# A fused attention and expert layer on eight cores: the first and the last down projection as one four-pass matmul, the down weights loaded at the head, the fold cut in two, and new orders on every engine

## The chip, the cores and the metric

The kernel runs on the eight cores of one Trainium2 chip. The cores exchange nothing while it runs: each owns two quarters of one of the four sequences, 512 of the 4096 tokens. A core has a matrix engine (TensorE, PE in the rows), VectorE (DVE), ScalarE (ACT), GpSimd (POOL), and SyncE (SP), which here only issues DMAs. The metric is the device time of one execution, in microseconds, on the slowest core. Lower is better.

## The reference, cut to what matters

```python
xn = layernorm(x)                                   # x: 4 x 1024 x 128
q, k, v = split(xn @ w_qkv + b_qkv)                 # 16 heads of 8
# heads 0 to 3 see all earlier keys, heads 4 to 15 only the last 32
s = concat(attend(q, k, v, mask)) @ w_out + b_out
cw = top-4 weights of 16 experts (sigmoid gate, 2 of 4 groups)
act = silu(xn @ Wg) * (xn @ Wu)                     # 16 experts of 64, one shared of 128
y = sum_e(act_e * cw_e) @ Wd + shared
out = x + s * silu(xn + y)
```

Two experts are put side by side into one 128-row tile, so the expert part is nine tiles: tile 0 is the shared expert, tiles 1 to 8 hold two routed experts each. A tile `n` goes through a gate and an up projection, a silu, a product ("times"), a product with the routing weights ("weigh", not for tile 0), and a down projection that adds into one PSUM bank, `y`.

## The kernel before, in words

Each core holds 512 own tokens, 512 other tokens of its sequence, and 64 tokens of halo for the local heads. There are no loops over tiles at run time. Five tables, `PE`, `SCALAR`, `VECTOR`, `POOL` and `SYNC` (lines 123 to 167), list the steps of each engine by name, and each engine walks its own table from first to last (lines 442, 544, 845, 1065, 1222). An entry such as `up.2.gate@1` is a step with the PSUM bank that it fills. An engine's queue is strictly in the order of its table, so a step that waits holds up all behind it. What a step waits for are semaphores: a bank that was filled or emptied (`full`, `taken`, `fill`, lines 391 to 404 and 522), a DMA that landed, an operand that is ready.

The stages, by the names that the prediction uses:

- Head. `x` and the weights are loaded, the tokens normalised and transposed (`xT`), and meanwhile TensorE runs matmuls on zeros (`idle`). Then come `q`, `k.0` (own keys), `k.1` (other tokens' keys, tile `ko`) and `k.2` (the halo's keys, tile `kh`).
- Planes. Queries and keys are split into two f16 parts and written to DRAM by SyncE (`q_planes`, `k_planes`, `o_planes`, lines 474 to 483), and read back in another layout as `q_strips`, `k_strips` and `o_strips` (lines 488 to 496). TensorE fills the time with gate and up projections (`up`, three matmuls each, line 826). `vn` projects values, `v` spreads them over blocks.
- Maxima. `max` and `gmax` compute scores once for the row maxima alone. The first `max` step waits for `k_strips` (line 633).
- Local heads: `score`, exponentials on ScalarE (line 951), `pv`, then `norm` (line 960) copies the sums out of PSUM and frees the bank.
- Global heads: `gtop` on VectorE, `qfull` on TensorE and ScalarE, `gscore`, exponentials, `gpv`, `sums`, `fold` (line 787), `ctx`.
- Expert part: `down` (line 827). The activations `hid` and the down weights are split into a high and a low part each. For a tile, ScalarE copies `hid` rounded into `hid_hi` (`hhi`, line 982), VectorE subtracts for `hid_lo` (`hlo`, line 1174), and TensorE does three matmuls (lines 838 to 840). The weights are split once, `dhi` on ScalarE and `dlo` on VectorE (line 1167). There are four buffers for the halves (`NHALF`).
- End: `proj` with the output weights, `z`, `tz`, `out`.

The routing runs on VectorE in six pieces, `route.0` to `route.5`; its result goes through DRAM too (`cwT`, `wrow`).

Of the kernel before, what the change touches and what calls it, by code (L numbers as in the profile page):

```python
# [13 lines left out]
F32 = mybir.dt.float32  # L14
# [109 lines left out]
idle.13.1.512@0 idle.11.1.512@1 idle.20.1.512@2 idle.15.1.512@3 idle.16.1.512@4 idle.9.2.512@5 idle.10.2.512@6  # L124
idle.19.1.512@7 idle.0.8.512@0 idle.2.2.512@1 idle.17.1.512@2 xT.0@3 idle.21.1.512@4 idle.14.1.512@5
idle.12.1.512@6 idle.22.1.512@7 idle.7.2.512@0 idle.18.1.512@1 q@2 k.0@4 gate@5 vn.0@6 xT.1@7 xT.2@0
up.2.gate@1 k.2@3 k.1@2 up.3.gate@5 up.4.gate@4 up.0.gate@6 up.1.gate@0 v.1@3 up.2.up@7 up.3.up@1 up.4.up@5
v.0@6 up.5.gate@4 up.5.up@2 up.0.up@3 cwT@0 vn.2@1 up.8.gate@7 max.2.0@5 gmax.own.0.0@0,3 max.2.1@4 max.1.1@7
up.6.gate@6 up.7.gate@2 gmax.own.1.0@1,3 max.0.1@0 max.1.0@4 gmax.own.1.2@6,7 gmax.x.0.0@5,1 gmax.full.0.2@3,2
max.0.0@0 vn.1@4 up.1.up@7 up.6.up@6 score.2.0@0 score.1.0@5 gmax.full.1.2@1,3 gmax.full.0.0@7,0 score.0.0@2  # L130
score.0.1@4 gmax.own.0.2@6,5 gmax.full.1.0@1,0 gmax.x.0.2@2,7 v.4@4 v.3@3 score.1.1@6 v.2@2 score.2.1@7
up.7.up@5 up.8.up@1 qfull.1@6 qfull.0@0 vbias@7 gscore.0.0@4,2 gscore.0.2@3,6 pv.2@7 pv.0@0 pv.1@1
gscore.1.2@2,3 down.6@7 down.5 down.4 gscore.1.0@0,4 gscore.3.2@5,3 gscore.3.0@6,2 down.0 gpv.0@4 gpv.1 down.8
down.1 down.7 down.2 gscore.4.2@0,1 gscore.2.0@2,3 gscore.2.2@6,4 gpv.3@5 down.3 gscore.4.0@1,2 fold.0@6 gpv.2
gpv.4 projl.0@4 fold.1@3 projg.0 projl.1@1 projg.1
# [3 lines left out]
ident small k32 repeat wqkhi xh.0 k16 xT.0 q whi.2 whi.3 k.0 whi.4 gate whi.1 vnh.0 xh.1 xh.2 whi.0 xT.2 k.2  # L139
xT.1 silu.2 silu.3 silu.0 silu.4 whi.5 k.1 identb whi.8 mask.win_max silu.1 mask.late cwT silu.5 vnh.2 silu.8  # L140
whi.6 hhi.0 whi.7 wglobal silu.6 mask.win_score silu.7 ones score.2.0 vg score.1.0 score.0.0 score.0.1 hhi.4
dhi score.1.1 hhi.5 hhi.6 score.2.1 qfull.1 qfull.0 gscore.0.1 gscore.0.2 norm.2 norm.0 gscore.0.0 gscore.1.3
gscore.0.3 gscore.1.2 hhi.8 hhi.7 gscore.1.1 gscore.1.0 hhi.1 hhi.2 norm.1 gscore.3.1 gscore.3.3 gscore.3.0
sums.0 gscore.3.2 hhi.3 gscore.4.3 gscore.2.0 gscore.2.2 gscore.2.3 gscore.2.1 gscore.4.0 gscore.4.1
gscore.4.2 tz.1 sums.1 tz.0
# [3 lines left out]
set.idle stats.0 ln.0 stats.1 xl.0 ln.1 q k.0 vnl.0 xl.2 xl.1 k.2 route.0 route.1 route.2 route.3 k.1 v.1  # L149
route.4 route.5 times.3 times.2 times.4 times.0 qx v.0 times.5 vnl.2 gmax.own.0.1 gmax.own.0.0 max.2.1 max.1.1  # L150
max.2.0 gmax.own.1.0 gmax.own.1.1 max.0.1 max.1.0 gmax.own.1.3 gmax.own.1.2 max.0.0 gmax.x.0.0 gmax.x.0.1
gmax.full.0.2 times.1 gmax.full.0.3 times.6 gmax.full.1.2 gmax.full.0.1 gmax.full.0.0 gmax.full.1.3
gmax.own.0.2 gmax.x.0.2 gmax.x.0.3 gmax.own.0.3 gmax.full.1.0 gmax.full.1.1 gtop v.4 v.2 v.3 vbias times.8
hlo.0 dlo hlo.6 hlo.5 times.7 hlo.4 hlo.8 hlo.1 hlo.2 hlo.7 lctx.1 hlo.3 lctx.0 z.0 z.1 ctx.0 z2.1 z2.0 ctx.1
# [4 lines left out]
set.vg set.local_ends set.low set.gtop set.half set.wglobal pow.0 wqklo pow.1 wlo.2 wlo.3 wlo.4 wlo.1 wlo.0  # L159
wlo.5 wlo.8 wlo.6 wlo.7 maxd.2.1 maxd.2.0 maxd.1.1 maxd.0.1 maxd.1.0 weigh.2 maxd.0.0 weigh.1 weigh.4 weigh.3  # L160
weigh.5 weigh.6 weigh.8 weigh.7
# [3 lines left out]
x.0 x.1 halo wqkv up.0 up.1 planes up.2 wout q k.0 k.2 qstrips kstrips down k.1 cwT ostrips wrows xres out.0  # L165
# [5 lines left out]
def tiles_of(step, bank):  # L171

    kind = step[0]
    if kind in ("vbias", "xT", "q", "k", "gate", "cwT", "vn", "v", "max", "score", "qfull", "fold", "up"):
        return [(step, bank[0], 1)]
    if kind == "projl":
        return [(("proj", step[1]), bank[0], 1)]
    if kind == "gmax":
        return [(("gmax", step[1], step[2], step[3] + i), b, 1) for i, b in enumerate(bank)]
# [29 lines left out]
def bank_of(tile):  # L209
    return PLACE[tile][0]  # L210
# [20 lines left out]

def half_of(n):

    return (nth(PE, ("down", n)) - 1) % NHALF


def build(nc, x, xT_res, w_qkv, w_out, small, w_up, w_down, c32, c16, c_planes, out):
    with ExitStack() as ctx:
# [147 lines left out]
        hi_by_scalar, hi_by_pool, hlo_ready, half_used = sem("hi_by_scalar"), sem("hi_by_pool"), sem("hlo_ready"), sem("half_used")  # L386
# [134 lines left out]
        def _(pe):  # L521
# [22 lines left out]
            for s, at in PE:  # L544
# [242 lines left out]
                elif kind == "fold":  # L787


# [3 lines left out]
                    taken(pe, ("gacc", 0))  # L793
                    ps = fill(s)
                    for last, weights, of in ((False, const32("fold_x")[:, 2 * BLK * u:2 * BLK * (u + 1)], sums[0][:, 0:PIECE]),
                                              (True, const32("fold"), sums[0][:, PIECE:2 * PIECE] if u == 0 else sums[1][:])):
                        if last:
                            taken(pe, ("gacc", u))
                        for part in range(2):
# [568 lines left out]
```

## Time and profile before

| | us |
|---|---|
| median of 3 runs | 79.38 (78.63 to 80.45) |
| profiled execution, its own time | 79.09 |
| its span on the slowest core | 77.2 |
| spans of the eight cores | 73.4 to 77.2 |
| TensorE busy | 70.0 (91%) |
| VectorE busy | 56.8 (74%) |
| ScalarE busy | 49.7 (64%) |
| GpSimd busy | 26.7 (35%) |

The span runs from the first to the last instruction of a core; the execution's own time is 1.9 us longer. All rows below are of this one execution, and where no core is named, of its slowest core, core 1. Busy time of TensorE contains the pipeline's overlap, so where matmuls follow one another without a gap the distance from start to start is the price of one.

### The profile page before, as it was taken

The numbers are of one execution on the slowest core, as the hardware profiler recorded it, in microseconds if no ns is written. First come the engines' busy times: TensorE is split into PE (matmuls) and PEld (weight loads), VectorE is DVE, ScalarE is ACT, GpSimd is POOL, SyncE is SP. The second block draws the span as 40 slices with busy tenths as digits, with TensorE's granted clock in tenths as the row PEclk, the third lists the DMA queues.
The fourth block names the chain that finished last, engine by engine and source line by source line (L and its number), as shares of the span: only waits on it lengthen the run. The fifth ranks groups of instructions, "written<-read, shape, count | busy, mean of one in ns | idle before, by whom it ended". The sixth has DMA issues, their size and how long they took to land.

```text
span 77.2 us, 2579 instructions; the slowest of 8 cores (73.4 to 77.2 us)
## 1 busy us (share of the span) xinstructions
PE 70.0 (91%) x1010; PEld 45.2 (59%) x1010; DVE 56.8 (74%) x150; ACT 49.7 (64%) x108; POOL 26.7 (35%) x38
## 2 busy tenths in 40 slices
PE   3999999999999819999999998999899999999930
PEld 1333549878887414845755464779666486456920
DVE  1063986987797994909999999949983596895760
ACT  0630329999994694089806494768999999995000
POOL 6905332691070042360956995008034000000000
PEclk9999999999999999569999999999999999999995
DMA  0889997185089871495595670000000000000011
GB/s 0 238 168 236 294 256 242 41 301 135 8 243 190 215 264 45 130 232 121 152 213 102 191 159 16 8 0 8 0 0 0 8 0 0 4 0 8 0 68 68
DMA packets 6395, 8.43 MB, mean 109 GB/s; under 512 B 1280, under 2 KB 4160, under 8 KB 6384
## 3 DMA queue, kind: packets, MB, share of 16 engines
q1 hardware_dynamic: 5808, 7.77, 37.4%
q10 hardware_dynamic: 576, 0.50, 2.7%
q8 instruction: 8, 0.13, 0.8%
q14 instruction: 3, 0.02, 0.2%
HBM read 7.04 MB, written 1.54 MB: 111 GB/s over the span
## 4 chain that ended last, share of the span: by engine, by line
PE 58%; DMA 19%; DVE 13%; issue 3%; POOL 1%; DVEq 1%; SPq 0%; ACT 0%; ACTq 0%
PE bank L540 40%; DMA k_strips<-k_planes 9%; DMA xin<-in_x 5%; DMA k_planes<-kh 5%; PE bank L533 4%; PE bank L537 4%; PE bank L534 3%; DVE down_lo L997 3%; PE bank L603 3%; DVE st L1074 2%; DVE hid_lo L997 2%; POOL y L1236 1%; DVE sT L1003 1%; DVE xin L1000 1%; PE bank L584 1%
## 5 line engine op out<-in xcount | busy, mean ns | idle before, releaser
L951 ACT ACTIVATE prob<-bank 128x512 f32<-128x512 f32 (+1 forms) x26 | 13.3, 577 | 5.1 <-PE bank L540 5.0
L1267 POOL TENSOR_TENSOR hid<-hid,wrow 128x512 f32<-128x512 f32 x8 | 10.6, 1345 | 9.8 <-DVE hid L997 9.8
L540 PE MATMUL bank<-idle 128*128 128x512 bf16 x28 | 9.2, 501 | 1.2 <-DVE idle L422 1.2
L1243 POOL TENSOR_TENSOR up_lo<-up_w,up_hi 128x256 fp32r<-128x256 f32 x9 | 6.4, 732 | 11.0 <-ACT up_hi L904 8.7
L997 DVE TENSOR_TENSOR hid_lo<-hid,hid_hi 128x512 fp32r<-128x512 f32 x9 | 5.9, 684 | 3.3 <-ACT hid_hi L982 3.3
L533 PE MATMUL bank<-xh,up_hi 128*128 128x512 f32 x18 | 8.1, 449 | 0.2 <-DVE hid L997 0.2
L537 PE MATMUL bank<-xl,up_hi 128*128 128x512 f32 x18 | 7.6, 422 | 0.0
L534 PE MATMUL bank<-xh,up_lo 128*128 128x512 f32 x18 | 7.6, 421 | 0.0
L985 ACT ACTIVATE hid<-bank 128x512 f32<-128x512 f32 x9 | 5.0, 594 | 3.6 <-PE bank L537 3.6
L540 PEld LDWEIGHTS bank<-idle 128*128 128x128 bf16 x28 | 3.4, 125 | 6.2 <-issue 3.8
L1150 DVE TENSOR_REDUCE mx_own<-bank 128x3 f32<-128x384 f32 x8 | 4.2, 550 | 3.1 <-PE bank L540 3.1
L540 PE MATMUL bank<-k_strips,q_strips 32*32 32x64 f16 (+3 forms) x240 | 4.6, 198 | 1.6 <-DMA k_strips<-k_planes 1.6
L997 DVE TENSOR_TENSOR hid<-hid,bank 128x512 f32<-128x512 f32 x9 | 5.8, 677 | 0.0
L982 ACT ACTIVATE hid_hi<-hid 128x512 fp32r<-128x512 f32 x9 | 5.5, 632 | 0.2 <-POOL hid L1267 0.2
L1250 POOL TENSOR_TENSOR maxd<-mxp,k 128x256 f16<-128x256 f32 x6 | 3.6, 614 | 5.3 <-DVE mxp L1134 5.3
L1148 DVE TENSOR_REDUCE mx_full<-bank 128x1 f32<-128x512 f32 x8 | 5.1, 681 | 0.0
L540 PEld LDWEIGHTS bank<-k_strips,q_strips 32*32 32x32 f16 (+1 forms) x240 | 2.8, 93 | 3.9 <-issue 3.9
L540 PE MATMUL bank<-prob,vg 128*32 128x256 f32 (+1 forms) x80 | 4.7, 361 | 0.0
L1074 DVE BATCH_NORM_STATS2 st<-xin 128x6 f32<-128x128 f32 x9 | 1.9, 277 | 3.4 <-DMA xin<-in_x 3.4
L540 PE MATMUL bank<-hid_hi,down_hi 128*128 128x512 f32 x9 | 4.1, 450 | 0.3 <-DVE hid_lo L997 0.3
L533 PEld LDWEIGHTS bank<-xh,up_hi 128*128 128x128 f32 x18 | 3.6, 201 | 1.1 <-issue 0.4
L537 PEld LDWEIGHTS bank<-xl,up_hi 128*128 128x128 f32 x18 | 3.7, 204 | 0.9
(168 smaller groups left out, 158.6 us busy)
## 6 DMA issues: line engine op xcount, KB each, us to landing
wrow<-cw_rows SPq DMA_DIRECT2D x8, 256.0 KB, 5.1
up_w<-in_w_up SPq DMA_DIRECT2D x3, 384.0 KB, 7.8
k_strips<-k_planes SPq DMA_DIRECT2D x1, 576.0 KB, 7.3
down_w<-in_w_down SPq DMA_DIRECT2D x1, 576.0 KB, 8.2
xin<-in_x SPq DMA_DIRECT2D x2, 256.0 KB, 4.0
q_strips<-q_planes SPq DMA_DIRECT2D x1, 512.0 KB, 5.9
k<-in_c ACTq DMA_DIRECT2D x1, 304.0 KB, 6.4
q_planes<-qk SPq DMA_DIRECT2D x1, 256.0 KB, 2.5
```

The source lines that it names most:

```text
L533: pe.matmul(ps, w_hi, x_hi, start=True, stop=False)
L534: pe.matmul(ps, w_lo, x_hi, start=False, stop=False)
L537: return pe.matmul(ps, w_hi, x_lo, start=False, stop=True)
L540: return pe.matmul(ps, w, m, start=start, stop=stop, skip_group_check=True)
L951: freed(s, act.activation(prob_of(s)[:, 0:cols], full(act, s)[:, 0:cols], ACT.Exp, scale=Q_SCALE))
L982: act.activation(hid_hi[:, half_of(n), :], hid[:, n, :], ACT.Copy).then_inc(hi_by_scalar, 1)
L985: freed(("up", n, "gate"), act.activation(hid[:, n, :], full(act, ("up", n, "gate"))[:], ACT.Silu))
L997: return dve.tensor_tensor(out_, a, b_, op)
L1148: ins = dve.tensor_reduce(mx_full[:, i, h:h + 1], ps[:], AX_X, ALU.max)
L1150: ins = dve.tensor_reduce(mx_own[:, i, h, :], ps[:, 0:3 * P].rearrange("p (a k) -> p a k", k=P), AX_X, ALU.max)
L1243: pool.tensor_tensor(up_lo[:, t], up_w[:, t], up_hi[:, t].bitcast(F32), ALU.subtract).then_inc(lo_ready, 1)
L1267: pool.tensor_tensor(hid[:, n, :], hid[:, n, :], wrow[:, TILES[n], :], ALU.mult).then_inc(hid_ready, 1)
```

## The change: what it does

1. The down projections of tile 0 and of tile 6 take `hid` and `down_w` as they are, in f32, in one matmul each (four passes over the array, as the change is named). Their `hhi` and `hlo` steps are gone. The other seven tiles are split as before. Tile 0 is now the first down projection on TensorE and tile 6 the last; before, tile 6 was the first and tile 0 the fourth.
2. The load of `down_w` moves from behind `k_strips` to the head, in front of the writes of `q` and `k`. The load of `wout` moves in front of the up weights, `xres` in front of the `wrow` loads, and the two writes of `k.1` in front of `k_strips`.
3. `fold` is cut into `foldx` (the part that needs the early sums alone) and `fold`.
4. All five tables are in a new order. The number of matmuls on zeros goes from 28 to 27.

```diff
 PE = steps("""
-... cwT@0 vn.2@1 up.8.gate@7 max.2.0@5 gmax.own.0.0@0,3 max.2.1@4 ...
+... up.2.up@0 vn.1@2 v.1@7 cwT@6 vn.2@3 v.0@1 up.8.up@0 up.7.gate@6 max.1.1@4 max.2.1@2 ...
-... gscore.0.0@4,2 gscore.0.2@3,6 pv.2@7 pv.0@0 pv.1@1 gscore.1.2@2,3 down.6@7 down.5 down.4 ...
+... qfull.0@2 qfull.1@6 pv.1@3 gscore.1.2@0,4 gscore.0.0@1,2 gscore.0.2@7,6 down.0@5 up.6.up@3 down.5 ...
 SCALAR = steps("""
+... score.1.1 norm.2 qfull.0 qfull.1 norm.0 norm.1 gscore.0.1 gscore.0.3 gscore.1.2 ...
...
+def halved(n):
+
+    return any((("hhi", n), ()) in engine for engine in (SCALAR, POOL))
+
+
+def half_turn(n):
+
+    return [s for s, _ in PE if s[0] == "down" and halved(s[1])].index(("down", n))
+
+
 def half_of(n):
 
-    return (nth(PE, ("down", n)) - 1) % NHALF
+    return half_turn(n) % NHALF
...
-                elif kind == "fold":
+                elif kind == "foldx":
...
+                elif kind == "fold":
+                    u = s[1]
+                    taken(pe, ("gacc", u))
...
                 elif kind == "down":
                     n = s[1]
-                    if lead:
-                        pe.wait_ge(dhi_ready, 1)
-                        pe.wait_ge(dlo_ready, 1)
-                    pe.wait_ge(hlo_ready, nth(VECTOR, ("hlo", n)))
-                    first = ("y",) not in opened
+                    first, last = nth(PE, s) == 1, nth(PE, s) == NUP
                     if first:
-                        opened.add(("y",))
                         fill(("y",))
-                    y, t, last = banks[bank_of(("y",))][:], TILES[n], nth(PE, s) == NUP
-                    over(y, down_hi[:, t, :], hid_hi[:, half_of(n), :], start=first)
-                    over(y, down_lo[:, t, :], hid_hi[:, half_of(n), :])
-                    over(y, down_hi[:, t, :], hid_lo[:, half_of(n), :], stop=last).then_inc(half_used, 1)
+                    y, t = banks[bank_of(("y",))][:], TILES[n]
+                    if not halved(n):
+                        if "down weights" not in opened:
+                            opened.add("down weights")
+                            pe.wait_ge(down_loaded, 16)
+                        if n == 0:
+                            taken(pe, ("up", 0, "up"))
+                        else:
+                            pe.wait_ge(hid_ready, nth(POOL, ("weigh", n)))
+                        ins = pe.matmul(y, down_w[:, t, :], hid[:, n, :], start=first, stop=last, skip_group_check=True)
+                    else:
+                        if "down halves" not in opened:
+                            opened.add("down halves")
+                            pe.wait_ge(dhi_ready, 1)
+                            pe.wait_ge(dlo_ready, 1)
...
+                        over(y, down_hi[:, t, :], hid_hi[:, half_of(n), :], start=first)
+                        over(y, down_lo[:, t, :], hid_hi[:, half_of(n), :])
+                        ins = over(y, down_hi[:, t, :], hid_lo[:, half_of(n), :], stop=last)
```

Three places of the new orders follow, as the built programs have them.

TensorE, ahead of the first `max` step. Before, from the transposes of the routing weights (`cw`) on:

```order
L590 MATMUL bank<-k,cw 16x128 x4
L603 MATMUL bank<-wqkv,xT 64x96
L533 MATMUL bank<-xh,up_hi 128x512
L534 MATMUL bank<-xh,up_lo 128x512
L537 MATMUL bank<-xl,up_hi 128x512
L540 MATMUL bank<-max_win,identb 128x512
L540 MATMUL bank<-k_strips,q_strips 32x32 x8
```

And with the change, from a step earlier on:

```order
L616 MATMUL bank<-wqkv,xT 128x32 x4
L626 MATMUL bank<-vn_hi,repeat 128x384
L627 MATMUL bank<-vn_lo,repeat 128x384
L603 MATMUL bank<-k,cw 16x128 x4
L616 MATMUL bank<-wqkv,xT 64x96
L626 MATMUL bank<-vn_hi,repeat 128x384
L627 MATMUL bank<-vn_lo,repeat 128x384
L546 MATMUL bank<-xh,up_hi 128x512
L547 MATMUL bank<-xh,up_lo 128x512
L550 MATMUL bank<-xl,up_hi 128x512
```

A second `up` step and then the first `max` follow. `vn.1` (the first row, on the other tokens) stood behind the maxima before and now stands ahead of them; of the `v` steps (`vn_hi,repeat`) two stood ahead of the maxima and now three do. The number of `up` steps ahead of them is twelve in both.

SyncE, around the planes. Before:

```order
L482 DMA k_planes<-kh 128x64
L483 DMA k_planes<-kh 128x2x64
L488 DMA q_strips<-q_planes 128x4x512
L492 DMA k_strips<-k_planes 128x4x576
L456 DMA down_w<-in_w_down 128x1152
L482 DMA o_planes<-ko 32x512
L483 DMA o_planes<-ko 32x1024
```

With the change:

```order
L467 DMA up_w<-in_w_up 128x768
L469 DMA down_w<-in_w_down 128x1152
L487 DMA q_planes<-qk 128x1024
L488 DMA q_planes<-qk 128x512
L495 DMA k_planes<-qk 128x512
L496 DMA k_planes<-qk 128x2x512
L495 DMA k_planes<-kh 128x64
L496 DMA k_planes<-kh 128x2x64
L501 DMA q_strips<-q_planes 128x4x512
L495 DMA o_planes<-ko 32x512
L496 DMA o_planes<-ko 32x1024
L505 DMA k_strips<-k_planes 128x4x576
```

The load of `down_w` went from behind `k_strips` to ahead of the first write of `q`, and the two writes of `ko` from behind `k_strips` to ahead of it.

VectorE, around the halo's keys (`kh`). Before:

```order
L997 TENSOR_TENSOR vn_lo<-bank,vn_hi 128x384
L997 TENSOR_TENSOR xl<-bank,xh 128x64
L997 TENSOR_TENSOR xl<-bank,xh 128x512
L1003 SCALAR_TENSOR_TENSOR kh<-bank,ksmall,kh 128x64
L1000 TENSOR_SCALAR sc<-th 128x64
```

With the change:

```order
L1029 TENSOR_TENSOR xl<-bank,xh 128x512
L1029 TENSOR_TENSOR xl<-bank,xh 128x64
L1032 TENSOR_SCALAR sc<-th 128x64
L1029 TENSOR_TENSOR sfc<-sc,ksmall 128x64
L1029 TENSOR_TENSOR two<-sfc 128x16x2
L1029 TENSOR_TENSOR two<-sfc 128x16x4
L1058 TENSOR_REDUCE gs<-two 128x16
L1035 SCALAR_TENSOR_TENSOR kh<-bank,ksmall,kh 128x64
L1032 TENSOR_SCALAR bs<-bank,ksmall 128x1
L1029 TENSOR_TENSOR vn_lo<-bank,vn_hi 128x384
L1035 SCALAR_TENSOR_TENSOR ko<-bank,ksmall,ko 32x512
```

The first routing piece (`sc` to `gs`) moved ahead of `kh`, and `vn_lo` behind it.

## Rows read from the trace of the kernel before

**Rows 1.** Spans and mean granted TensorE clock of cores, slowest and fastest.

```profile
core 1: 77.2 us, clock 0.965
core 2: 73.4 us, clock 0.998
```

**Rows 2.** Page, 40 slices of 1.93 us: TensorE busy, its clock, DMA rate.

```profile
PE   3999999999999819999999998999899999999930
PEclk9999999999999999569999999999999999999995
GB/s 0 238 168 236 294 256 242 41 301 135 8 243 190 215 264 45 130 232 121 152 213 102 191 159 16 8 0 8 0 0 0 8 0 0 4 0 8 0 68 68
```

**Rows 3.** The chain that ended last: start us, length us, what it was.

```profile
17.60 3.68 DMA k_planes<-kh
...
21.35 7.29 DMA k_strips<-k_planes
...
31.51 0.72 PE bank L533
...
33.95 0.43 PE bank L537
...
37.76 1.01 PE bank L603 x8
38.77 0.31 PE bank L533
...
40.01 0.23 PE bank L537
...
45.58 0.37 PE bank L613
45.95 0.17 PE bank L614
...
69.58 4.45 PE bank L540 x68
```

**Rows 4.** Timeline of TensorE: start us, us, instruction, count, idle before and releaser.

```profile
26.78 0.39 PE L540 MATMUL bank<-max_win,identb 128*128 128x512 bf16 x1
28.78 0.43 PE L540 MATMUL bank<-k_strips,q_strips 32*32 32x32 f16 x36 [1.61 <-DMA k_strips<-k_planes]
...
51.82 3.34 PE L540 MATMUL bank<-prob,vbd 128*64 128x32 f32 x108
...
56.04 0.47 PE L540 MATMUL bank<-hid_hi,down_hi 128*128 128x512 f32 x1 [0.28 <-DVE hid_lo L997]
...
70.37 0.70 PE L540 MATMUL bank<-ctxT,wout 128*128 128x256 f32 x2
```

**Rows 5.** DMA issues: transfer, queue, count, KB each, median us to landing.

```profile
down_w<-in_w_down SPq DMA_DIRECT2D x1, 576.0 KB, 8.2
...
q_planes<-qk SPq DMA_DIRECT2D x1, 128.0 KB, 2.9
...
o_planes<-ko SPq DMA_DIRECT2D x1, 64.0 KB, 7.1
```

**Rows 6.** Timeline of SyncE's queue.

```profile
18.18 2.27 SPq L488 DMA_DIRECT2D q_strips<-q_planes  x1
```

**Rows 7.** Timeline of VectorE, first and last instruction of the first routing piece.

```profile
17.51 0.28 DVE L1000 TENSOR_SCALAR sc<-th 128x64 f32<-128x64 f32 x1 [0.31 <-issue]
...
18.57 0.25 DVE L1026 TENSOR_REDUCE gs<-two 128x16 f32<-128x96 f32 x1
```

**Rows 8.** Timeline of ScalarE in the last third.

```profile
50.73 1.04 ACT L965 ACTIVATE q_full<-bank 128x256 f16<-128x256 f32 x2 [1.14 <-PE bank L540]
...
61.21 0.37 ACT L960 ACTIVATE ctxT<-bank 32x256 f32<-32x256 f32 x1
...
65.69 3.74 ACT L951 ACTIVATE prob<-bank 128x384 f32<-128x384 f32 x8
```

**Rows 9.** Page, groups of instructions: busy us, mean ns | idle before, releaser.

```profile
L982 ACT ACTIVATE hid_hi<-hid 128x512 fp32r<-128x512 f32 x9 | 5.5, 632 | 0.2 <-POOL hid L1267 0.2
```

More of the change, by code:

```diff
@@ L129 @@
[L129 to L133, printed above, removed]
@@ L141 @@
[L141 to L145, printed above, removed]
+ident small k32 repeat wqkhi xh.0 k16 xT.0 q whi.4 whi.1 k.0 whi.5 xh.1 whi.8 gate xh.2 vnh.0 xT.2 whi.2 k.2
@@ L146 @@
+sums.1 tz.0
 """)
 VECTOR = steps("""
[L149 to L153, printed above, removed]
@@ L154 @@
-hlo.0 dlo hlo.6 hlo.5 times.7 hlo.4 hlo.8 hlo.1 hlo.2 hlo.7 lctx.1 hlo.3 lctx.0 z.0 z.1 ctx.0 z2.1 z2.0 ctx.1
+set.idle stats.0 ln.0 stats.1 xl.0 ln.1 q k.0 xl.1 xl.2 route.0 k.2 vbias vnl.0 k.1 route.1 route.2 route.3
+route.4 v.3 route.5 times.4 times.2 times.1 qx v.0 times.8 max.1.1 max.2.1 max.2.0 vnl.2 max.0.0 times.5
+gmax.own.0.1 v.1 max.1.0 gmax.own.1.2 gmax.own.0.3 gmax.own.0.0 gmax.own.1.3 max.0.1 v.2 gmax.own.0.2
+gmax.own.1.1 gmax.own.1.0 gmax.full.1.3 gmax.full.1.2 gmax.full.0.1 gmax.full.0.2 gmax.full.0.3 v.4
@@ L158 @@
 POOL = steps("""
-set.vg set.local_ends set.low set.gtop set.half set.wglobal pow.0 wqklo pow.1 wlo.2 wlo.3 wlo.4 wlo.1 wlo.0
-wlo.5 wlo.8 wlo.6 wlo.7 maxd.2.1 maxd.2.0 maxd.1.1 maxd.0.1 maxd.1.0 weigh.2 maxd.0.0 weigh.1 weigh.4 weigh.3
-weigh.5 weigh.6 weigh.8 weigh.7
+set.low set.gtop set.half set.wglobal set.local_ends set.vg pow.0 wqklo pow.1 wlo.1 wlo.5 wlo.4 wlo.2 wlo.0
+wlo.8 wlo.7 wlo.6 wlo.3 maxd.2.0 maxd.1.1 maxd.0.0 maxd.2.1 maxd.1.0 maxd.0.1 weigh.1 weigh.2 weigh.4 weigh.5
+weigh.7 weigh.3 weigh.8 weigh.6
 """)
 SYNC = steps("""
-x.0 x.1 halo wqkv up.0 up.1 planes up.2 wout q k.0 k.2 qstrips kstrips down k.1 cwT ostrips wrows xres out.0
+x.0 x.1 halo wqkv wout up.0 up.1 planes up.2 down q k.0 k.2 qstrips k.1 kstrips cwT ostrips xres wrows out.0
 out.1
@@ L177, in tiles_of @@
         return [(("proj", step[1]), bank[0], 1)]
+    if kind == "foldx":
+        return [(("fold", step[1]), bank[0], 1)]
     if kind == "gmax":
@@ L978, in _ @@
                         act.wait_ge(hid_ready, nth(POOL, ("weigh", n)))
[L979 removed]
+                    used = half_turn(n) + 1 - NHALF
                     if used > 0:
@@ L1261, in _ @@
                     pool.tensor_copy(hid_hi[:, half_of(n), :], hid[:, n, :]).then_inc(hi_by_pool, 1)
+                elif kind == "dlo":
+                    pool.wait_ge(dhi_ready, 1)
+                    pool.tensor_tensor(down_lo[:], down_w[:], down_hi[:].bitcast(F32), ALU.subtract).then_inc(dlo_ready, 1)
+                elif kind == "hlo":
+                    n = s[1]
+                    if (("hhi", n), ()) in POOL:
+                        pool.drain()
+                    else:
+                        pool.wait_ge(hi_by_scalar, nth(SCALAR, ("hhi", n)))
+                    pool.tensor_tensor(hid_lo[:, half_of(n), :], hid[:, n, :], hid_hi[:, half_of(n), :].bitcast(F32), ALU.subtract).then_inc(lo_by_pool, 1)
                 elif kind == "weigh":
```

67 lines of the change are left out of this document (43 added, 24 removed).

## The prediction, as it was put on record

> **What bounds the kernel now.** I read the cores first. Core 1 spans 77.2 us and core 2 73.4 [rows 1], though both run the same program. The fast one was granted full clock nearly throughout (0.998), the slow one 0.965. The time is that of the slowest core, so part of the 3.8 us between them is a loss that is not in the program's order.
>
> The strips of the page tell where [rows 2]. TensorE is busy in nearly every slice; the hole is slice 14 (27.0 to 28.95 us, busy 1 tenth). Two slices later its clock reads 5 and 6 tenths, for some 3 us, and then full speed again. So the granted clock fell to its lower level (1.2 of 2.4 GHz) behind the one long idle stretch.
>
> The chain of waits names the hole's cause [rows 3]: the halo's keys are written to DRAM (3.68 us), `k_strips` is read back (issued at 21.35, 7.29 us), and then TensorE alone carries the chain to 74.03, when the last output projection ends. The timeline of TensorE says the same from its side [rows 4]: it stood at the first maximum at 26.78, and waited 1.61 us for `k_strips`. From 28.78 on it is TensorE's own queue, 45.25 us of it.
>
> So three things set the end: when `k_strips` lands, how much TensorE work stands behind it, and the clock.
>
> **The work moved ahead of the wait.** With the change TensorE does `vn.1` and one `v` step more before it asks for `k_strips`. They cost 1.01 us (the eight records at L603) and 0.37 + 0.17 us (L613, L614) [rows 3]: together 1.55 us, which leaves the stretch behind the wait. It fills the hole: TensorE now arrives at 26.78 + 1.55 = 28.33, and I take 28.5, since an `up` step may wait a little for a bank.
>
> **When `k_strips` lands.** Three edits pull at it.
>
> The routing piece ahead of `kh` on VectorE takes 1.31 us (17.51 to 18.82) [rows 7]; `vn_lo` leaves that place, so I take half of it: `kh` is written some 0.7 us later, and `k_strips`, which waits for that write, is issued near 22.0 in place of 21.35. Two writes of `ko` now stand ahead of it on SyncE. They can be issued while the write of `kh` is under way (3.68 us [rows 3]), so I count them at nothing. If that write were done sooner, they would cost their issue.
>
> The load of `down_w` (576 KB) used to be issued right behind `k_strips`, and the two were in flight together: `down_w` took 8.2 us to land [rows 5]. Without it `k_strips` should land faster than in 7.3 us. At the 190 to 264 GB/s of slices 12 to 14 [rows 2] its own 590 kB need 2.2 to 3.1 us, so it gets back up to that. I take 6.0 to 6.5 us: landing at 28.0 to 28.5, just when TensorE arrives. Bounds: 27 below, and above what rival B gives.
>
> But `down_w` now lies ahead of the writes of `q`. The head's loads run at 242 to 294 GB/s up to slice 6 and are over in slice 7 (41 GB/s) [rows 2]; another 590 kB at that rate take 2.0 to 2.4 us, to about 16. The writes of the planes start in slice 8 (from 15.4). I take 0.6 us of delay for them, inside the delay of `kh` that is counted above. The rows warn of more: a write of 128 KB into a nearly empty queue landed in 2.9 us, one of 64 KB issued behind `k_strips` and `down_w` in 7.1 [rows 5]. The Trainium skill has a rule on this (DMA: Bandwidth & Descriptors, "Queues, rings and completion order"): one engine's row of rings is consumed in order, so what is issued later on SyncE starts behind what is already there. The 7.1 us agree with it. By that rule this edit speaks against the change, and the result would be between the forecast and rival B; by the row on the loads alone it costs nothing.
>
> So the stretch behind the wait starts at 28.5 instead of 28.78: 0.28 us gained.
>
> **The clock.** The two `up` steps at the lower clock took from 31.51 to 34.38, 2.87 us; the same two at full clock from 38.77 to 40.24, 1.47 us [rows 3]. If the hole closes, as above, nothing lets the clock fall: 1.40 us gained on the slowest core. Lower bound nothing, if the hole stays.
>
> **The four-pass matmuls.** They cost TensorE more. Three matmuls of 512 columns take 3 x 0.23 = 0.70 us [rows 3]. For one of 512 columns in f32 there is no row. From below: four passes at 0.23, 0.92 us. From above: the output projection's 256 columns took 0.70 in two records [rows 4], twice that is 1.40. Nearest is L603, four f32 matmuls of 128 columns in 1.01 us [rows 3]. I take 1.0 us, 0.3 more for each, 0.6 for both (bounds 0.4 and 1.4).
>
> What they save elsewhere, I count at nothing on the path: two `hid_hi` copies at 0.63 us on ScalarE [rows 9] and two subtractions on VectorE. The new order also puts one `norm` (four copies at 0.38) ahead of `q_full`. ScalarE worked from 50.73 to 69.43 [rows 8] almost without a pause, and so bounded the last third together with TensorE. Some 2.8 us come off it there; but TensorE's own queue then still stands. Were TensorE to have slack, 1.3 of them would count. The wait of 0.28 us for the first `hid_lo` behind `dlo` [rows 4] goes, since `down.0` and `up.6` now stand ahead of it.
>
> **The new wait.** `up.6.up` fills bank 3, which `pv.1` held and which ScalarE frees at the end of `norm.1`. ScalarE comes there after two `q_full` copies (1.04) and eight copies of 0.38, 4.1 us [rows 8]. TensorE has in that time `pv.1` (a third of 3.34, 1.1 us [rows 4]), the four-pass matmul (1.0) and three pairs of `gscore`, which I leave at 1.3 by guess: a wait of 0.7 us (bounds 0 and 2.0). Queued behind it on TensorE are all the other down projections and the rest of `gscore`. `foldx`, and the loads of `wout` and `xres`, are worth nothing on the path: they fill or use time in which TensorE has other work.
>
> **The sum**, against the profiled execution's 79.09: start -0.28, work moved -1.55, clock -1.40, four-pass +0.6, `hid_lo` wait -0.28, new wait +0.7. That is -2.2, and 76.9 us. The median of the runs stands 0.3 above the profiled one, which would make 77.2; a core that no longer loses its clock should vary less, and I say 77.0.
>
> The fast cores say the same: core 2 had no loss of clock to give back, so it gains little or nothing from this, and with 73.4 + 1.9 = 75.3 it shows where the program would end if all cores kept their clock.
>
> **Rivals.**
>
> A, *the wait stays*. `kh` comes later still, and `ko`'s two writes do hold up `k_strips`, so that it lands 1.4 us behind TensorE's arrival, near 29.9. Then TensorE idles about as long as before and the clock falls again: 77.0 + 1.4 + 1.4 = 79.8, no change. For it: three edits delay the write and one speeds up the read. Against: the read had a large transfer beside it, which goes.
>
> B, *the down weights hold up the planes*, ending slower. If the writes of `q` and `k` wait until `down_w` is wholly through, `q_strips` is issued 2.3 us later (at 20.5 in place of 18.18 [rows 6]), its 2.27 us and `ko`'s writes follow, and `k_strips` is issued near 24.2 and lands after 7.3 us at 31.5. The start moves by 3.0 us against the forecast and the clock falls: 77.0 + 3.0 + 1.4 = 81.4. It decides from a landing of 31.1 on. For it: the 7.1 us in [rows 5]. Against: the queue was nearly idle in slice 7 [rows 2], so most of the load finds room.
>
> C, *the last third eats it*. The clock is won, but the four-pass matmul costs its upper bound (0.8 more in all) and the wait for bank 3 is 2.0 instead of 0.7: 77.0 + 0.8 + 1.3 = 79.1, no change. For it: TensorE has no slack in slices 29 to 37 [rows 2]. Against: nothing else waits for that bank.
>
> That the change does not do what it says would show as `hid_hi` copies for nine tiles instead of seven; the built order speaks against it.
>
> **Numbers.** Forecast 0.52 (its own range 75.2 to 78.0), A 0.18, B 0.09, C 0.14; 0.07 is left for a larger gain (under 75.2) and for what I do not see. The time is the forecast's, 77.0. The range 75.1 to 80.2 takes in the forecast, A and most of C, and leaves out B. A measurement of this kernel can tell 2% from no change, 1.6 us. Under 77.8 lie most of the forecast and the larger gain, 0.55; above 81.0 lie B and a little else, 0.11; between them 0.34.
>
> **What would show it.** `k_strips` landing at or before TensorE's arrival near 28.5, and no slice of the slowest core at half clock: right on the main step. Eight spans closer together than 73.4 to 77.2. The f32 matmul of the down projection at 0.9 to 1.4 us. A wait of TensorE for ScalarE's copy just before `up.6.up`. Wrong: `q_strips` issued after 20 us (B), or a gap of TensorE over 1 us ahead of the first maximum with half clock behind it (A); or all that in order and the last third longer than before (C).

## The result, and the profile after

The changed kernel took 82.81 us (82.27 to 83.56 in four runs), the kernel before 79.23 beside it: 1.047 times the time, 95% interval 1.039 to 1.056. It is slower, by 3.6 us, where 77.0 was forecast. A chip has executions in which some cores show a lower clock whatever the kernel; the ratios with an interval, here and below, leave these out, the medians don't.

The spans and clocks of the cores, which answer to [rows 1]:

```profile
core 0: 80.9 us, clock 0.946
core 1: 77.4 us, clock 1.000
core 2: 80.1 us, clock 0.979
...
core 6: 80.5 us, clock 0.974
```

Even the core that kept its clock (core 1) needs 77.4, where the best one before needed 73.4. So this is not the old loss of clock on a few cores. The strips of the slowest core, core 0, in 40 slices of 2.02 us (compare [rows 2]):

```profile
PE   4996999849999997898999169899879999999940
PEclk9999999985899999999999995799999999999995
```

The hole of slice 14 is gone. There are two new ones, slice 8 (16 to 18 us) and slices 22 and 23 (44.5 to 48.5), and the clock falls behind both. The timeline of TensorE shows what they are (start, busy us, and in brackets the idle time before and what ended it; compare [rows 4]):

```profile
15.39 0.40 PE L550 MATMUL bank<-xl,up_hi 128*128 128x512 f32 x1
17.28 0.30 PE L546 MATMUL bank<-xh,wqk_hi 128*128 128x64 f32 x1 [1.50 <-ACT xh L940]
...
30.87 0.43 PE L553 MATMUL bank<-k_strips,q_strips 32*32 32x32 f16 x36 [0.16 <-issue]
...
44.44 0.42 PE L553 MATMUL bank<-q_strips,k_strips 32*32 32x32 f16 x35
47.16 0.18 PE L553 MATMUL bank<-q_strips,k_strips 32*32 32x32 f16 x1 [2.30 <-issue]
...
58.04 1.12 PE L856 MATMUL bank<-hid,down_w 128*128 128x512 f32 x2 [0.20 <-ACT denT L992]
59.69 0.48 PE L546 MATMUL bank<-xh,up_hi 128*128 128x512 f32 x1 [0.52 <-ACT denT L992]
```

At the first maximum (30.87) TensorE no longer waits for `k_strips`: `k_strips` is there first. But TensorE comes 2 us later than the old kernel came with its wait. Early on it stood 1.50 us waiting for `xh.2`. In the middle it stood 2.30 us and "issue" is named: it waited for nothing that the profile shows. The same place on ScalarE, whose queue is in order:

```profile
13.83 0.60 ACT L940 ACTIVATE xh<-bank 128x512 fp32r<-128x512 f32 x1
16.59 0.42 ACT L936 ACTIVATE up_hi<-up_w 128x256 fp32r<-128x256 f32 x1 [2.17 <-DMA up_w<-in_w_up]
...
17.02 0.22 ACT L940 ACTIVATE xh<-bank 128x64 fp32r<-128x64 f32 x1
```

This `up_hi` step is `whi.8`. It needs the third part of the up weights, which the chain of waits names (start, us, what; compare [rows 3]):

```profile
7.08 9.49 DMA up_w<-in_w_up
...
44.86 2.30 issue
...
70.90 0.86 PE bank L856 x2
```

The new order put `whi.8` ahead of `gate`, `xh.2` and `k.2` on ScalarE; in the old one it stands a dozen steps behind `xh.2`. And the third part lands later, at 16.6, because `down_w` is issued right behind it and shares the way (on the eight cores the third part took 7.6 to 9.7 us and landed at 15.4 to 16.8; before, 5.8 to 7.8 us and 13.0 to 15.3).

Worked out over the eight cores of the profiled runs, from the q projection to the first maximum and from there to the last matmul; idle is the sum of TensorE's gaps over 0.15 us, and each stretch at half clock cost 1.71 us on the core that had it:

```
mean of 8 cores, us          before   after   old orders + four-pass + load (below)
q to first maximum            17.4     21.1     16.9
  idle                         1.1      2.4      0.6
  lost to half clock           0        0.6      0
  the work itself             16.3     18.0     16.4
first maximum to last matmul  44.0     44.5     43.1
  idle                         0.65     2.3      0.4
  lost to half clock           0.65     0.45     0
  the work itself             42.7     41.8     42.7
```

The work itself came near the forecast: 1.75 more ahead of the first maximum (1.55 forecast), 0.85 less behind it (0.95 forecast, moved work less the four-pass matmuls; that the second number fits is luck, as is shown below). What was not forecast is idle time, 1.3 more ahead of it and 1.65 more behind it, and 0.6 at half clock ahead of it.

### The profile page after: what moved, and what is told of

The parts are those of the page before. It is cut to its first block, busy times and chain, and to the rows that moved or that the text cites. A ratio compares the mean times of both kernels' runs of the same rounds, so it can differ in the third digit from the quotient of the medians.

```text
span 80.9 us, 2559 instructions; the slowest of 8 cores (77.4 to 80.9 us)
## 1 busy us (share of the span) xinstructions
PE 69.4 (86%) x1000; PEld 45.9 (57%) x1007; DVE 58.8 (73%) x148; ACT 48.7 (60%) x106; POOL 28.2 (35%) x38
## 4 chain that ended last, share of the span: by engine, by line
PE 60%; DMA 12%; DVE 8%; SPq 7%; issue 6%; DVEq 2%; ACT 1%
PE bank L553 35%; DMA up_w<-in_w_up 12%; PE bank L546 7%; PE bank L550 6%; PE bank L547 6%; DVE hid_lo L1029 3%; DVE down_lo L1029 3%; DVEq L1233 2%; PE bank L626 1%; PE bank L616 1%; DVE sT L1035 1%; SPq L480 1%; SPq L467 1%; PE bank L856 1%; SPq L461 1%
## 5 line engine op out<-in xcount | busy, mean ns | idle before, releaser
L1309 POOL TENSOR_TENSOR hid<-hid,wrow 128x512 f32<-128x512 f32 x8 | 12.2, 1541 | 12.8 <-DVE hid L1029 12.3
L553 PE MATMUL bank<-idle 128*128 128x512 bf16 x27 | 7.6, 437 | 1.2 <-DVE idle L435 1.2
L1029 DVE TENSOR_TENSOR hid_lo<-hid,hid_hi 128x512 fp32r<-128x512 f32 x7 | 6.8, 992 | 0.0
L553 PEld LDWEIGHTS bank<-q_strips,k_strips 32*32 32x32 f16 x216 | 2.1, 93 | 5.4 <-issue 5.4
L936 ACT ACTIVATE up_hi<-up_w 128x256 fp32r<-128x256 f32 x9 | 3.7, 417 | 2.2 <-DMA up_w<-in_w_up 2.2
L553 PE MATMUL bank<-q_strips,k_strips 32*32 32x64 f16 (+1 forms) x216 | 2.8, 189 | 2.3 <-issue 2.3
L1166 DVE TENSOR_REDUCE mxp<-bank 128x8 f32<-128x512 f32 x6 | 4.1, 684 | 0.6 <-PE bank L553 0.6
L1178 DVE TENSOR_REDUCE mx_x<-bank 128x2 f32<-128x512 f32 x4 | 2.7, 684 | 2.5 <-PE bank L553 2.5
```

What stands on the lines that cost most here:

```text
L553: return pe.matmul(ps, w, m, start=start, stop=stop, skip_group_check=True)
L1029: return dve.tensor_tensor(out_, a, b_, op)
L1166: freed(s, dve.tensor_reduce(mxp[:, g, PBLK * p:PBLK * (p + 1)], full(dve, s)[:].rearrange("p (j q) -> p j q", q=2 * BLK), AX_X, ALU.max))
L1309: pool.tensor_tensor(hid[:, n, :], hid[:, n, :], wrow[:, TILES[n], :], ALU.mult).then_inc(hid_ready, 1)
```

## The experiments

**Where the loss lies: orders, operations or load.** Theory: the new orders carry it; rivals: the four-pass matmuls, or the load at the head, do. The first kernel has the old orders and loads and only the operations (`hhi` and `hlo` of tiles 0 and 6 are out of the old tables, `fold` is cut in two).

```diff
-hlo.0 dlo hlo.6 hlo.5 times.7 ...
+dlo hlo.5 times.7 ...
+                        ins = pe.matmul(y, down_w[:, t, :], hid[:, n, :], start=first, stop=last, skip_group_check=True)
```

> The kernel before, with its own orders and loads, and of the change only the operations: tiles 6 and 0 as one four-pass matmul each, their hid_hi and hid_lo steps gone, fold cut in two. By the prediction's terms (0.3 to 0.4 more for each matmul, 0.28 less waiting for the first hid_lo, ScalarE freer) the time is between 0.4 less and 0.7 more than the kernel before: no change that can be told. If the operations themselves carried the loss, it would be 3 us slower.

Measured: 80.5 us beside 80.7. The operations cost nothing that can be told: from start to start a four-pass matmul takes 0.81 us here, the three matmuls of a split tile 0.78 before. Then the kernel before with only the load moved:

```diff
-... up.2 wout q k.0 k.2 qstrips kstrips down k.1 ...
+... up.2 wout down q k.0 k.2 qstrips kstrips k.1 ...
```

> The kernel before with only the load of the down weights moved to the head, in front of the writes of q. Theory L (the load delays the third up part): the third part lands about 1 us later, ScalarE's whi.0, which needs it and stands ahead of xT.2 and k.2, waits 0.5 to 1 us, kh is written 0.5 to 1 us later, k_strips lands sooner after its issue (under 6 us); start and time within 1 us of the kernel before. By the prediction's own term (k_strips without the down weights beside it) alone: the wait for k_strips on the slow cores goes, 1 to 2 us faster.

Measured: 78.1 beside 80.7. The up loads took up to 9.7 us, but `kh` was written at 16.9 in the mean (16.65 before) and `k_strips` issued at 20.9 as before, and it landed 5.3 to 6.8 us later (5.3 to 7.4 before). It took 6.1 in the mean, 6.5 before: the prediction's term for this load (6.0 to 6.5) was right, in the old orders. Idle time ahead of the first maximum was 0.6, 1.1 before; but it was 0.7 in the kernel above too, which left the load in its place, so one execution does not show that the load took it away. And the load did hold up the writes of `q`: `q_strips` was issued at 18.5 to 19.5, 17.4 to 18.2 before. Both together:

```diff
-hlo.0 dlo hlo.6 hlo.5 times.7 ...
+dlo hlo.5 times.7 ...
-... up.2 wout q k.0 k.2 qstrips kstrips down k.1 ...
+... up.2 wout down q k.0 k.2 qstrips kstrips k.1 ...
```

> The kernel before with its own orders, and two parts of the change: the four-pass matmuls (with the cut fold) and the load of the down weights at the head. Theory O (the loss of the change is in its new orders, the operations are neutral and the load at the head is a gain in the old orders): 1 to 2.5 us faster than the kernel before, spans within 2 us of one another. Rival (the operations and the load cost as well, only less): same or slower than before.

Measured: 76.7 (76.1 to 80.5) beside 80.2. Its spans and its clock strip, of its slowest core:

```profile
core 1: 73.4 us, clock 0.989
...
core 6: 74.9 us, clock 1.000
```

```profile
PEclk9999999999999999999999999999999999999999
```

The same kernel once more, with more runs:

> The old orders with the four-pass matmuls and the load of the down weights at the head, once more, beside the two that follow. If the loss is in the new orders alone, 1 to 3 us faster than the kernel before (76.5 to 77.5), first maximum near 27.5 in the mean.

Measured: ratio to the kernel before 0.967, interval 0.956 to 0.979 (median 78.6 beside 80.2). This kernel beats both. So two parts of the change together give the time that was forecast for the whole, though by another sum, as no work is moved in them. What the change has beyond them, the new orders of all five tables, costs some 6 us against them (1.047 for 0.967 of the kernel before). The gain is not in every execution: in the one profiled here core 0 still waited 1.30 us for `k_strips`, fell to half clock, and its span was 77.6 us.

**The head.** Theory L: `whi.8` and the late third part hold up ScalarE, and so TensorE. Rival R: it is VectorE, where the first routing piece now stands ahead of `kh`. First the load goes back, then `whi.8`.

```diff
-... up.2 down q k.0 k.2 qstrips k.1 kstrips cwT ...
+... up.2 q k.0 k.2 qstrips k.1 kstrips down cwT ...
```

> The changed kernel with the load of the down weights behind k_strips again. Theory L (the load at the head makes the third up part land late, and ScalarE's whi.8, which needs it, holds up xh.2 and all behind it): the third up part lands at 15.5 to 16 us instead of 16.6, TensorE's pause ahead of k.2 shrinks from 1.50 to 0.3 to 0.6 us, the first maximum starts 1 to 2 us earlier on every core; time 80.3 to 81.5. Rival R (the routing piece that now stands ahead of kh on VectorE is what delays the start): kh is still written after 19.3 us and the time stays within 0.6 of 82.8. The pause of TensorE in the middle (0.3 to 2.3 us) stays by either.

```diff
-... k.0 whi.5 xh.1 whi.8 gate xh.2 vnh.0 xT.2 whi.2 k.2 whi.0 k.1 whi.6 ...
+... k.0 whi.5 xh.1 gate xh.2 vnh.0 xT.2 whi.2 k.2 whi.0 k.1 whi.8 whi.6 ...
```

> The changed kernel with whi.8 behind k.1 in ScalarE's order, the down weights still loaded at the head. Theory L: the third up part still lands near 16.6 us, but nobody waits for it: the pause of TensorE ahead of k.2 is under 0.3 us, no half clock at 17 to 21 us, kh is written near 18.3 instead of 20.0, k_strips is issued near 21 and the first maximum starts near 28.2 on the median core (31.2 now); time 79 to 80.5. Rival R (VectorE's order): kh after 19.3, time within 0.6 of 82.8. Rival P (the down weights hold up the writes of the planes whatever ScalarE does): kh is early, but q_strips is still issued after 20.5 and the start moves by under 1 us.

Measured: 83.8 and 82.9 us beside 78.8, no gain that can be told. Yet the wait that they were to remove was gone (ScalarE stood at most 0.25 at `whi.8` in the first, and not at all in the second), and the first maximum started 0.7 and 0.8 us earlier in the mean (30.8 and 30.7 for 31.5). TensorE of the second, on a core that kept its clock, shows what took its place:

```profile
19.23 0.47 PE L546 MATMUL bank<-xh,up_hi 128*128 128x512 f32 x1 [0.41 <-DVE kh L1035]
26.03 0.42 PE L626 MATMUL bank<-vn_hi,repeat 128*128 128x384 f32 x1 [0.49 <-DVE vbd L1029]
27.30 0.60 PE L603 MATMUL bank<-k,cw 128*16 128x128 f32 x4 [0.67 <-DVE hid L1029]
30.32 0.43 PE L553 MATMUL bank<-k_strips,q_strips 32*32 32x32 f16 x36
```

Three waits for VectorE, 1.57 us, hidden until then behind the one for ScalarE. (The last is named after VectorE's running step; what TensorE needs there are the routing weights `cw`, written just before.) In the old orders none of them is over 0.3. Next, on top of that, the routing piece on VectorE and the transposes of `cw` on TensorE:

```diff
-... xl.1 xl.2 route.0 k.2 vbias vnl.0 k.1 ...
+... xl.1 xl.2 k.2 vbias vnl.0 route.0 k.1 ...
-... cwT@6 vn.2@3 v.0@1 up.8.up@0 up.7.gate@6 ...
+... vn.2@3 v.0@1 up.8.up@0 cwT@6 up.7.gate@6 ...
```

> The changed kernel with whi.8 behind k.1 on ScalarE, the first routing piece behind k.2, vbias and vnl.0 on VectorE, and the transposes of the routing weights (cwT) behind up.8.up on TensorE. With whi.8 moved alone TensorE lost 1.6 us to VectorE instead: 0.4 waiting for kh, 0.5 for vbd, 0.67 for the routing weights (cw). Theory V (what then bounds the start is VectorE's later routing): kh is written near 17.3, the waits for kh and cw go, the one for vbd stays; the first maximum starts near 29.5 in the mean (30.7 with whi.8 alone, 31.5 in the changed kernel); time 81 to 82, because the pause in the middle stays. Rival K (k_strips becomes the bound): a wait for k_strips of over 0.5 us at the first maximum, start still over 30.3.

Measured: 85.2 beside 80.7. `kh` was written at 17.2 as expected, but the start did not move (30.7 to 31.5 on six cores, 33.5 and 33.7 on two that began their q projection late and ran at half clock ahead of the maxima; the kernel with two loads in flight below, which has these edits too and lost no clock there, starts at 31.0 in the mean). Neither theory V nor K holds: no core waited for `k_strips`. The waits moved once more:

```profile
26.15 0.42 PE L626 MATMUL bank<-vn_hi,repeat 128*128 128x384 f32 x1 [0.84 <-DVE vbd L1029]
27.94 0.47 PE L546 MATMUL bank<-xh,up_hi 128*128 128x512 f32 x1 [0.34 <-DVE hid L1029]
30.08 0.48 PE L546 MATMUL bank<-xh,up_hi 128*128 128x512 f32 x1 [0.77 <-ACT cwT L957]
```

Last, each suspect by itself in the old orders, where nothing else is late:

```diff
-... vnh.0 xh.1 xh.2 whi.0 ... identb whi.8 mask.win_max ...
+... vnh.0 xh.1 whi.8 xh.2 whi.0 ... identb mask.win_max ...
```

> The old orders with operations and load, and whi.8 put ahead of xh.2 on ScalarE, as the change has it. Theory L (that place, with the third up part late, is a main cause): ScalarE waits 1.5 to 2.2 us for the third part, TensorE waits 1 to 1.5 us ahead of k.2 and falls to half clock for some steps, kh is written 1 to 2 us later, the first maximum is 2 to 3 us later than without; time 79 to 80. Rival V (VectorE's order is the cause and ScalarE has slack here): the first maximum moves by less than 0.7 us.

```diff
-... xl.2 xl.1 k.2 route.0 route.1 ...
+... xl.2 xl.1 route.0 k.2 route.1 ...
```

> The old orders with operations and load, and the first routing piece put ahead of kh on VectorE, as the change has it. Theory V: kh is written 1.3 us later and the bank of k.2 comes free later, the first maximum is 0.7 to 1.5 us later, time 0.7 to 1.5 us above the kernel without. Theory L: kh 1.3 us later, but k_strips, which waits for SyncE's queue as well, is issued at most 0.7 us later and the first maximum moves by less than 0.5; same time within 0.5.

Measured: ratios to the kernel before 0.977 (0.964 to 0.991) and 0.990 (0.978 to 1.002), beside 0.967 (0.956 to 0.979) without either; the intervals overlap. The first maximum starts at 27.6 and 27.3 in the mean, 27.7 without. With `whi.8` early, ScalarE stood 0.35 to 1.97 us there on four cores and not at all on the other four, and TensorE behind it 0.63 to 2.25; core 4:

```profile
16.03 0.42 ACT L936 ACTIVATE up_hi<-up_w 128x256 fp32r<-128x256 f32 x1 [0.87 <-DMA up_w<-in_w_up]
```

So neither entry makes the start late by itself. But the first test brings back only part of the wait: ScalarE stood 0.46 at `whi.8` in the mean, 1.64 in the changed kernel, as the third part lands earlier here (15.5 in the mean, 16.4 there) and ScalarE comes to it at 15.1 or later (14.4 to 15.2 there). In the new orders the start is late by a sum: 27.5 with the old orders, operations and load, 1.6 more of work, 1.9 more of idle time and 0.6 at half clock, from a q projection that begins 0.15 earlier, which is 31.5. Of the changed kernel's 2.4 of idle time 1.0 in the mean is the wait for `xh.2` behind `whi.8`, 0.75 the one for `cw`, and the rest smaller ones, most of them for VectorE. The half clock came behind the first on one core and behind the second on two; core 7 of the changed kernel:

```profile
28.53 0.60 PE L603 MATMUL bank<-k,cw 128*16 128x128 f32 x4 [1.03 <-DVE hid L1029]
...
30.26 0.63 PE L547 MATMUL bank<-xh,up_lo 128*128 128x512 f32 x1
```

The waits that come up when one is taken away are shown; which entries could be put back to win them all was not found.

**The pause in the middle.** It stands at the same matmul on seven cores, 0.28 to 2.30 us long. Theory F: TensorE waits for its own instructions. The page counts 8 packets in an instruction queue (q8), and the trace has their times. TensorE has 2,104 to 2,111 recorded instructions (matmuls, weight loads and waits for semaphores), and most of the packets start some 250 of them apart. Six cores of the changed kernel, us:

```
core   1000th instruction   fetch starts   ends   TensorE goes on   pause
0            41.8               44.7       45.6        47.16         2.30
1            41.6               42.4       43.9        45.00         0.37
2            41.6               43.2       44.5        46.26         1.60
3            42.2               43.7       44.9        46.41         1.18
4            42.5               44.0       45.3        46.79         1.20
5            42.4               43.5       45.1        46.63         1.22
```

TensorE goes on 1.1 to 1.8 us after the fetch has ended, at the 1205th or 1211th recorded instruction. The kernel before fetches late too (up to 1.7 us behind the 1000th) and pauses there on two cores only, for 0.28 us: the 205 to 211 instructions behind that point take 3.7 us there, 2.9 in the new order. (In the old orders with the load at the head, one core paused 1.1 there.) The two first tests move work, and take traffic away:

```diff
-... gmax.x.0.0@7,5 gmax.x.0.2@3,2 gmax.full.1.0@6,0 up.0.up@1 up.3.up@4 ...
+... gmax.x.0.0@7,5 up.0.up@1 gmax.x.0.2@3,2 gmax.full.1.0@6,0 up.3.up@4 ...
```

> The changed kernel with up.0.up (three matmuls, 0.7 us at full clock) moved from behind the last score step to ahead of the last two gmax steps, so that it lies between the thousandth TensorE instruction and the place of the middle pause. Theory F (the pause is a wait for a block of TensorE's own instructions, which is fetched when the block before it begins, near instruction 1000, and lands too late for the dense run of small matmuls): the work fills the pause, which shrinks by about 0.7 us on the cores that have one (1.2 to 2.3 now); time 82.0 to 82.3. Rival (the pause belongs to that matmul or to something it reads): the pause keeps its length, time unchanged at 82.8.

Measured: 1.064 times before (1.051 to 1.077), and the pauses as they were (mean of the eight cores' longest pause named "issue" 1.06 for 1.11). It tells nothing: the step now stands behind the boundary, not ahead of it, as its trace shows.

```diff
                     sp.wait_ge(cw_written, 16)
+                    full(sp, ("score", 0, 1))
```

> The changed kernel with the eight loads of the routing rows (2 MB) held back until the last local score step is filled, near 46 us instead of 31.4. Theory F with contention (the fetch of the instruction block waits behind the packets of these loads): the fetch near instruction 1000 starts within 0.5 us of it instead of 0.8 to 2.9, the middle pause is under 0.5 us on all cores; time 81 to 82, unless GpSimd's weigh steps then wait for the last rows, which would cost at the down projections. Theory F by density alone (too many small matmuls for the fetch, whatever the queues hold): the fetch starts as late as now and the pause stays over 1 us.

Measured: 1.166 (1.154 to 1.179). The fetch started 0.2 to 0.4 us behind the 1000th instruction on all cores, as theory F with contention has it. But the time is spoilt: ScalarE's `hhi.1` stands ahead of `score.1.0` and needs the first rows, so TensorE waited 7.4 us and more for ScalarE. A test of the count, and a better one of the traffic:

```diff
-... idle.0.8.512@6 ...
+... idle.0.32.128@6 ...
```

> The changed kernel with eight of the matmuls on zeros cut into 32 of a quarter of the columns: 24 matmuls (up to 48 instructions) more on TensorE at the head, the same columns. Theory F (the pause stands at a boundary between two blocks of TensorE's instructions, whichever matmul that is): the middle pause stays at the same count of instructions (near the 1205th to 1211th recorded), so it comes 24 to 48 instructions earlier in the program, still inside score.0.1 or in score.0.0, not at the 36th small matmul of score.0.1; its length and the time stay (82 to 84). Rival (the pause belongs to that matmul, its bank or its operands): it stays at the 36th small matmul.

```diff
                     for i in range(NWP):
...
+                        if i == 2:
+                            full(sp, ("score", 0, 1))
                         for e in range(2):
```

> The changed kernel with the last four of the eight loads of routing rows held back until the score step score.0.1 is filled; the first four go as now, so that no step that ScalarE needs early is held. Theory F with contention: the fetch near instruction 1000 starts within 0.5 us of it (0.4 to 2.9 late now), the middle pause is under 0.5 us on all cores (0.3 to 2.3 now) and no clock is lost behind it; time 1 to 1.5 us less than the changed kernel's 82.8. Theory F by density alone: fetch on time or not, the pause keeps over 0.8 us in the mean and the time stays.

Measured for the first, 86.4 us: with 24 matmuls more at the head, the pause of cores 3 and 7 came 24 matmuls earlier in the program, at the same 1211th instruction, here core 7:

```profile
45.01 0.26 PE L553 MATMUL bank<-q_strips,k_strips 32*32 32x32 f16 x11
46.22 0.36 PE L553 MATMUL bank<-q_strips,k_strips 32*32 32x64 f16 x25 [0.95 <-issue]
```

It was ahead of the 36th matmul of this step, and is now ahead of the 12th. So it does not belong to a matmul, a bank or an operand. On all eight cores a pause of 0.75 to 1.57 came up at the 695th or 699th instruction, 512 earlier: another boundary. Measured for the second, 83.7: the fetch starts 0.2 to 0.4 us behind the 1000th instruction, and no core has the pause. Core 2, where 1.60 us were:

```profile
43.42 0.42 PE L555 MATMUL bank<-q_strips,k_strips 32*32 32x32 f16 x36
43.78 0.49 PE L555 MATMUL bank<-o_strips,qx 32*128 32x256 f16 x8
...
50.74 0.42 PE L555 MATMUL bank<-prob,vbd 128*64 128x64 f32 x6 [1.58 <-issue]
```

But the held loads now run later, and on four cores the next boundary (the 1467th, or 1460th) has the pause; the other four stood 1.4 to 2.4 us a few steps behind it, for a reason that was not traced. Traffic and place are both shown; the time was not won. Fewer loads in flight:

```diff
-                            third = 2 * i + e - 3
+                            third = 2 * i + e - 2
```

(on top of the edits to VectorE and the routing)

> The same as the kernel with VectorE's routing and cwT moved, with two loads of routing rows in flight instead of three. Theory F (the middle pause is a late block of TensorE's instructions, fetched behind the packets of these loads): the fetch near instruction 1000 starts at most 0.8 us late (0.4 to 2.9 with three), the pause falls from 1.2 to under 0.7 in the mean; time 0.5 to 1 us under that kernel. Rival (the pause is set by the dense matmuls alone): fetch and pause as before, same time.

Measured: 82.2 beside 80.7, the fetch 0.3 to 1.4 us late (up to 1.3 with three in flight), and the longest pauses named "issue" 0.73 in the mean, 0.70 with three. Two loads hold up the fetch as three do.

**The prediction's first step by itself**, in the good kernel: work into the hole ahead of `k_strips`.

```diff
-... up.8.gate@7 max.2.0@5 ... max.0.0@0 vn.1@4 up.1.up@7 ...
+... up.8.gate@7 vn.1@0 max.2.0@5 ... max.0.0@0 up.1.up@7 ...
```

> The same, and vn.1 (1.01 us of TensorE) moved ahead of the first maximum, ScalarE's copy of it (vg) behind silu.8. The prediction's step that work moved ahead fills the hole in front of k_strips, tried by itself: on cores that waited for k_strips (0.2 to 1.3 us) the first maximum starts as before and the rest is 1.0 shorter; on cores that did not wait it starts 1.0 later and nothing is won; slowest core 0 to 1 us faster than without the move. Rival: the move opens a wait of its own (for bank 0, or for ScalarE), the first maximum is over 1 us later everywhere and the time is the same or worse.

Measured: 80.3 us, 76.7 without (the quickest runs 78.0 and 76.1). From the q projection to the first maximum it took 0.7 longer (17.7) for 0.95 of work, so 0.2 of idle time was filled. But the rest, which should have shrunk by 1.0, took 43.4 (43.1 and 43.5 in the two executions without). `vn.1` had stood between the maxima, and without it TensorE ran through its instructions faster than they came; core 5:

```profile
34.85 0.27 PE L553 MATMUL bank<-o_strips,qx 32*128 32x256 f16 x1
36.74 0.39 PE L553 MATMUL bank<-o_strips,qx 32*128 32x256 f16 x1 [1.62 <-issue]
```

That is the 699th instruction, and the clock fell behind it (3.4 us lost on that core). Pauses of 0.5 to 1.6 stand at the 699th, 950th or 1211th instruction of five cores, at the 699th on three; in the two executions without the move no core has one at the 699th. So, as far as one execution with the move shows, the larger matmuls among the small ones had covered the fetch.

## Why the prediction was wrong, point by point

- **TensorE's arrival at 28.5, "since an `up` step may wait a little for a bank"**: the step that failed. It came at 30.7 to 33.0, 31.5 in the mean. The 1.55 of moved work was near (1.75); the term left out is the waits for ScalarE and VectorE on the way there, 2.4 us in the mean where the kernel before has 0.25 besides its wait for `k_strips`, and 0.6 at half clock. I read where TensorE waits in the old order and added work to it, though all five orders were new: what each engine needs early, and stands in order behind, was not read from the new tables. `whi.8` ahead of `xh.2`, with `down_w` behind the third up part, could have been seen in them.
- **"If the hole closes, nothing lets the clock fall"**: failed with it. The hole closed, and the clock fell behind two others, 1.71 us each on core 0. A stretch at half clock cost the kernel before 1.71 too, not 1.40: two `up` steps were counted, and the stretch goes on behind them.
- **Work behind the start is 1.55 less 0.6 shorter**: 0.85 for 0.95, and the nearness is luck. Added up by groups of matmuls, 1.7 left the stretch (`vn.1`, the `v` step, and `vbias`, which was not counted), the four-pass pair cost 0.16 more, and the other matmuls took 0.7 longer in the new order (those on `q_strips,k_strips` 2.54 for 2.23). Why they did was not tested. What was won was then eaten by idle time, half of it pauses at instruction boundaries (1.1 in the mean, 2.3 on core 0). The kernel before shows no such pause over 0.3; the moved steps were counted as pure work, and were cover as well.
- **`k_strips`**: issued at 22.3 to 22.9 (22.0 forecast), landing 5.9 to 6.9 us later (6.0 to 6.5). Near, though by another way: `kh` was 2.9 to 3.4 us later, not 0.7, and its write then took 1.7 to 2.1 us, not 3.0 to 4.0.
- **`down_w` at the head costs nothing beyond the delay of `kh`**: right for `k_strips`, as the old orders with the load show (issued at 20.9 to 21.4 in the mean of a kernel, 20.9 without it). The rule cited from the Trainium skill (DMA: Bandwidth & Descriptors, "Queues, rings and completion order") would have put the load in front of the writes of `q` and `k`; it did slow the second `q` write (128 KB, 3.1 to 5.0 us for 2.2 to 3.1), but in the old orders the start was not later for it. What it also delayed was the third up load, issued just before it.
- **The four-pass matmul**: 0.86 on the chain, 0.81 in the old orders, 1.0 taken; three matmuls in a row were put at 0.70, and a split tile took 0.78. So the term of 0.6 for both should have been 0.1. The row taken as nearest (`vn.1`, 1.01) did not fit: the timeline has its matmuls with 32 columns (`128x32`), not 128.
- **The new wait ahead of `up.6.up`**: 0.52 on every core, 0.20 more ahead of `down.0`; 0.7 forecast. Right in place and in size, the size with a term that had been guessed.
- **Rivals**: the time is nearest to B's 81.4, and its sign was seen (`q_strips` issued at 20.8 to 21.3), but most of it has another cause. `q_strips` stands behind the write of `kh` on SyncE, and `kh` was late by the waits; with the load at the head and old orders it is issued 1.1 to 1.5 later in the mean, not 2.3, and `k_strips` at most 0.5. A and C did not come as described. The spread of the cores stayed (77.4 to 80.9); with the old orders, operations and load it was 73.4 to 74.9 in one execution and 73.0 to 77.6 in another.

## What to carry to other kernels

When orders written out by hand are replaced, read for each in-order engine which early step needs a late load or another engine, and what stands behind it; a hole filled on one engine is worth nothing if the filler itself waits. Before a large instruction is taken out from between many small ones, count the instructions that follow at the same speed: the large ones may be what lets the next instructions arrive. A sign that two causes share (here a late `q_strips`) decides nothing; ask for one that only one of them has.

## What the runs showed of the hardware

TensorE can wait for its instructions. The pauses named "issue" that were traced among the maxima and local scores stand 256 recorded instructions apart (699, 955, 1211, 1467; a few less on cores with records missing), and each ends 1.1 to 1.8 us after a 16 KB packet of the instruction queue. At the boundary followed here the packet started 0.2 to 0.4 us behind the 1000th instruction with none of the large loads in flight, and 0.3 to 2.8 us in the changed kernel, with three in flight. The Trainium skill (Runtime: NRT & Kernel Launch, "Instruction fetch mechanics") has the 16 KiB blocks of 256 instructions, fetched while the block before is executed, and calls the cost of a boundary mostly hidden; the blocks agree with this trace, the cost does not: up to 2.3 us, and a fall of the clock behind it.

One more thing was seen and not tested: the routing step `two`, which took 0.33 us for its two instructions on VectorE before, took 1.35 on core 0 of the changed kernel while GpSimd ran three `up_lo` steps beside it.
